# A two-layer decoder on one core: expert numbers kept in registers in the routed feed-forward, and another order of work in the joined last stage

## The diff under test

In the stage ff each engine loads all 40 expert numbers into registers before the loop: PE and ACT the first 20 ahead of the preparation for the last stage and the other 20 behind it, DVE all 40 ahead of its part `vector_keys`. The transfer that fills the sorted buffer in device memory now waits for the tokens to be loaded. In the stage tl ScalarE does the gates of the tiles 0 and 1 of unit v-1 at the end of step v, behind the token scalings and before `norm5`; DVE does `gated` of both tiles at the beginning of the next step; and the second half of the rounding of the wide layer (`quant_h`) is done by DVE in place of GpSimd.

```diff
             sp.wait_ge(filled, 2)
+            for u in range(U):
+                sp.wait_ge(x_ld[u], 16)
             sp.dma_start(x_sorted.rearrange("(n p) d -> p n d", p=P), xs[:]).then_inc(zeroed, 16)
...
+            pe.wait_ge(own, at("expert"))
+            expert_of = [pe.value_load(expert[0:1, n:n + 1], min_val=0, max_val=E - 1) for n in range(SLOTS // 2)]
             ahead.tensor(pe, ident, xps)
             pe.wait_ge(f_ld, 16 * len(experts))
-            pe.wait_ge(own, at("expert"))
+            expert_of += [pe.value_load(expert[0:1, n:n + 1], min_val=0, max_val=E - 1) for n in range(SLOTS // 2, SLOTS)]
...
             def outward(u):
-                ex = [pe.value_load(expert[0:1, 2 * u + t:2 * u + t + 1], min_val=0, max_val=E - 1) for t in range(2)]
...
-                                      w2[:, bass.ds(ex[t], 1), c * D:(c + 1) * D].rearrange("p a d -> p (a d)"),
+                                      w2[:, bass.ds(expert_of[2 * u + t], 1), c * D:(c + 1) * D].rearrange("p a d -> p (a d)"),
...
+            sc.wait_ge(own, at("expert"))
+            expert_of = [sc.value_load(expert[0:1, n:n + 1], min_val=0, max_val=E - 1) for n in range(SLOTS // 2)]
             ahead.scalar(sc, xps)
             sc.wait_ge(f_ld, 16 * len(experts))
-            sc.wait_ge(own, at("expert"))
+            expert_of += [sc.value_load(expert[0:1, n:n + 1], min_val=0, max_val=E - 1) for n in range(SLOTS // 2, SLOTS)]
             def first_weights(u):
-                ex = [sc.value_load(expert[0:1, 2 * u + t:2 * u + t + 1], min_val=0, max_val=E - 1) for t in range(2)]
...
             done("b1s", V.tensor_reduce(b1s[:], b1p[:], axis=AX.X, op=ALU.add))
+            expert_of = [dve.value_load(expert[0:1, n:n + 1], min_val=0, max_val=E - 1) for n in range(SLOTS)]
             ahead.vector_keys(dve, xps)
...
             def residual(u):
-                ex = [dve.value_load(expert[0:1, 2 * u + t:2 * u + t + 1], min_val=0, max_val=E - 1) for t in range(2)]
...
 # tail_stage, ScalarE, in step v
-                if unit(v - 2):
-                    gate(v - 2, 0)
-                    gate(v - 2, 1)
                 if unit(v - 3):
                     turn_h(v - 3, 0)
...
                     grow(v - 2)
                 if unit(v - 3):
                     norm7(v - 3)
+                if unit(v - 1):
+                    gate(v - 1, 0)
+                    gate(v - 1, 1)
                 if unit(v):
                     norm5(v)
...
 # tail_stage, VectorE
+            def quant_h(u, t):
+                k = u % 2
+                dve.wait_ge(hr_done, NT * u + t + 1)
+                past(dve, hT_mm, 2 * (u - 2) + t // 2 + 1)
+                V.tensor_scalar(hq[k][:, t, :], hr[k][:, t, :], ROUND, 127.0, ALU.subtract,
+                                ALU.min).then_inc(hq_done, 1)
...
                 if unit(v - 2):
                     gated(v - 2, 0)
+                    gated(v - 2, 1)
                 if unit(v - 1):
                     scale_x(v - 1)
                 if unit(v):
                     soften(v)
-                if unit(v - 2):
-                    gated(v - 2, 1)
...
                     residual5(v)
+                if unit(v - 2):
+                    quant_h(v - 2, 0)
+                    quant_h(v - 2, 1)
                 if unit(v + 1):
                     of_input(v + 1)
                 if unit(v):
                     shifted5(v)
+                if unit(v - 2):
+                    quant_h(v - 2, 2)
+                    quant_h(v - 2, 3)
...
 # tail_stage, GpSimd: quant_h and its four calls in step v are taken out
```

More of the change, by code:

```diff
@@ L1385, in _ @@
             A(df[:], df[:], ACT.Exp).then_inc(exp_done, 1)
+            sc.wait_ge(own, at("expert"))
+            expert_of = [sc.value_load(expert[0:1, n:n + 1], min_val=0, max_val=E - 1) for n in range(SLOTS // 2)]
             ahead.scalar(sc, xps)
             sc.wait_ge(f_ld, 16 * len(experts))
-            sc.wait_ge(own, at("expert"))
+            expert_of += [sc.value_load(expert[0:1, n:n + 1], min_val=0, max_val=E - 1) for n in range(SLOTS // 2, SLOTS)]
             def first_weights(u):
-                ex = [sc.value_load(expert[0:1, 2 * u + t:2 * u + t + 1], min_val=0, max_val=E - 1) for t in range(2)]
                 for t in range(2):
                     ahead_of(sc, h_mm, 2 * u + t - 3)
-                    A(w1t[u % 2][t][:], w1[:, bass.ds(ex[t], 1), :].rearrange("p a f -> p (a f)"),
+                    A(w1t[u % 2][t][:], w1[:, bass.ds(expert_of[2 * u + t], 1), :].rearrange("p a f -> p (a f)"),
                       ACT.Copy).then_inc(w1t_done, 1)
@@ L1513, in residual @@
             def residual(u):
-                ex = [dve.value_load(expert[0:1, 2 * u + t:2 * u + t + 1], min_val=0, max_val=E - 1) for t in range(2)]
                 for t in range(2):
                     n = 2 * u + t
-                    i = V.scalar_tensor_tensor(xb[u % 2][:, t, :], b2[:, bass.ds(ex[t], 1), :].rearrange("p a d -> p (a d)"),
+                    i = V.scalar_tensor_tensor(xb[u % 2][:, t, :], b2[:, bass.ds(expert_of[2 * u + t], 1), :].rearrange("p a d -> p (a d)"),
                                                xs[:, n, PM:PM + 1], xs[:, n, 0:D], ALU.mult, ALU.add)
@@ L2583, in weights @@
                                 ALU.mult).then_inc(norm_done, 1)
[L2585 to L2590, removed]
             power(irstd, imv, ivar, irstd_done, 0)
@@ L2602, in _ @@
                     biased(v + 1)
-                if unit(v - 2):
-                    quant_h(v - 2, 0)
                 if unit(v):
                     power(rstd5, mv5, var5, rstd5_done, v)
-                if unit(v - 2):
-                    quant_h(v - 2, 1)
                 if unit(v + 1):
                     power(irstd, imv, ivar, irstd_done, v + 1)
-                if unit(v - 2):
-                    quant_h(v - 2, 2)
-                    quant_h(v - 2, 3)
 def bf16_bits(a):
```

## What the kernel has to compute

```python
def _L0_ffn_ref(x, switch_w, switch_b, w1, b1, w2, b2):   # E, F = 8, 512
    t = x.reshape(-1, d)
    route_prob = jax.nn.softmax(t @ switch_w + switch_b, axis=-1)
    routes = jnp.argmax(route_prob, axis=-1)
    for e in range(n_experts):
        h = jax.nn.gelu(t @ w1[e] + b1[e])
        y = h @ w2[e] + b2[e]
        out = jnp.where((routes == e)[:, None], y, out)
    out = out * jnp.max(route_prob, axis=-1)[:, None]

def _act_quant(x):
    scale = 127.0 / jnp.clip(jnp.max(jnp.abs(x), axis=-1, keepdims=True), 1e-05)
    return jnp.clip(jnp.round(x * scale), -128.0, 127.0) / scale   # in value

def _L1_ffn_ref(x, w_gate, w_up, w_down):                 # 128 -> 512 -> 128
    gate = jax.nn.silu(_bitlinear(x, w_gate))             # _bitlinear: act_quant(x) @ weight_quant(w).T
    up = _bitlinear(x, w_up)
    return _bitlinear(gate * up, w_down)

x = _layernorm(x + _L0_attn_ref(...))     # stage mb
x = _layernorm(x + _L0_xattn_ref(...))    # stage xa
x = _layernorm(x + _L0_ffn_ref(...))      # stage ff
x = _layernorm(x + _L1_attn_ref(...))     # stage sa
x = _layernorm(x + _L1_xattn_ref(...))    # stage tl, first half
x = _layernorm(x + _L1_ffn_ref(...))      # stage tl, second half
```

## Baseline

| what | value |
|---|---|
| median of 3 runs | 1613.86 us (1608.05 to 1614.35) |
| the profiled execution: its time, its span | 1611.13 us, 1609.2 us |
| stage ff, main loop (20 units) | about 903 to 1015 us of the span |
| stretch 912 to 1010 us of it, 98 us: PE, DVE, ACT, POOL busy | 76.59, 59.92, 60.98, 46.82 us, granted clock 1.00 |
| stage tl | about 1394 to 1609 us of the span |
| tl: start of the token scalings (L2358) in three steps on the chain that ended last | 1464.73, 1486.10, 1508.29 us |
| tl: rounding of the wide layer on POOL, L2589, 128x512 each, x32 | 61.5 us busy, mean 1921 ns |

### Its profile

How to read it: one execution, slowest core, us unless ns; L and a number is a source line. 1 busy time by engine, 2 the same in 40 slices (tenths; PEclk the granted TensorE clock), 3 DMA queues, 4 the chain that set the end, 5 groups by cost and what they waited for, 6 DMA issues and landing times. The chain is left out here.

```text
span 1609.2 us, 23346 instructions
## 1 busy us (share of the span) xinstructions
PE 1231.3 (77%) x7412; PEld 710.3 (44%) x7442; DVE 1103.1 (69%) x2072; ACT 872.1 (54%) x1426; POOL 928.5 (58%) x963
## 2 busy tenths in 40 slices
PE   4689889989987398999863677269999999456542
PEld 2234433444432254566562576135555555234421
DVE  1699999989989336888815366456776766258772
ACT  3786687687684023444411466126666666346663
POOL 1688989989878302443415355286666661136664
PEclk9799999999999779999965899679999999755565
DMA  4131231231230300000064300100000000100000
GB/s 130 69 105 41 79 112 47 78 112 47 72 106 7 80 0 15 21 22 28 14 145 179 91 24 26 45 11 11 15 15 15 15 9 8 34 20 19 16 14 20
DMA packets 70442, 77.19 MB, mean 48 GB/s; under 512 B 9376, under 2 KB 59232, under 8 KB 69824
## 3 DMA queue, kind: packets, MB, share of 16 engines
q1 hardware_dynamic: 66880, 69.23, 14.3%
q0 software_dynamic: 2304, 4.79, 0.8%
q10 hardware_dynamic: 1152, 1.85, 0.3%
HBM read 59.71 MB, written 16.14 MB: 47 GB/s over the span
## 5 line engine op out<-in xcount | busy, mean ns | idle before, releaser
L656 POOL TENSOR_TENSOR mb_g<-mb_h,mb_crep 128x1024 f32<-128x1024 f32 x128 | 300.3, 2357 | 61.7 <-DVE mb_h L587 53.0
L587 DVE TENSOR_TENSOR_SCAN mb_h<-mb_dA,mb_dBx 128x1024 f32<-128x1024 f32 x128 | 291.4, 2276 | 9.4 <-issue 8.6
L350 PE MATMUL mb_yps<-mb_g,mb_ident 128*128 128x512 f32 x512 | 252.3, 617 | 28.3 <-POOL mb_g L656 28.2
L580 DVE TENSOR_TENSOR mb_dBx<-mb_du,mb_dBx 128x1024 f32<-128x1024 f32 x128 | 154.8, 1210 | 39.8 <-POOL mb_du L688 32.6
L460 ACT ACTIVATE mb_dA<-mb_dl,mb_a_neg 128x510 f32<-128x510 f32 x256 | 166.4, 710 | 24.1 <-DVE mb_h L587 23.8
L1933 DVE TENSOR_REDUCE sa_mx<-sa_mps 128x3 f32<-128x384 f32 x256 | 130.5, 551 | 54.7 <-PE sa_mps L1743 52.5
L1860 ACT ACTIVATE sa_p<-sa_sps 128x384 f32<-128x384 f32 x256 | 112.2, 493 | 95.5 <-PE sa_sps L1759 93.8
L350 PEld LDWEIGHTS mb_yps<-mb_g,mb_ident 128*128 128x128 f32 x512 | 97.6, 194 | 123.5 <-issue 69.5
L990 POOL TENSOR_TENSOR xa_e<-xa_e,xa_rc 128x1024 f32<-128x1024 f32 x32 | 60.2, 1902 | 113.6 <-DVE xa_rc L965 113.6
L337 PE MATMUL mb_dBx<-mb_bc,mb_sel 128*128 128x512 bf16 x234 | 73.7, 391 | 15.9 <-DVE mb_h L587 14.7
L2589 POOL TENSOR_SCALAR tl_hq<-tl_hr 128x512 bf16<-128x512 f32 x32 | 61.5, 1921 | 18.2 <-ACT tl_hr L2358 16.2
(11 more groups left out here) (369 smaller groups left out, 3024.5 us busy)
## 6 DMA issues: line engine op xcount, KB each, us to landing
mb_crep<-mb_c_rows SPq DMA_DIRECT2D x64, 512.0 KB, 4.0
ff_w<-ff_w_w SPq DMA_DIRECT2D x2, 2048.0 KB, 12.9
x_sorted<-ff_xs SPq DMA_DIRECT2D x1, 2640.0 KB, 17.9
ff_xs<-x_sorted SPq DMA_DIRECT2D x10, 264.0 KB, 5.3
mb_xt<-x SPq DMA_DIRECT2D x8, 256.0 KB, 4.2
x<-mb_xo SPq DMA_DIRECT2D x8, 256.0 KB, 2.3
xa_xt<-x SPq DMA_DIRECT2D x16, 128.0 KB, 2.1
x<-xa_xo SPq DMA_DIRECT2D x16, 128.0 KB, 1.8
```

Of the source, the lines that this page charges most:

```text
L350: m = pe.matmul(yps[:], ident[:], g[S % R][:, e, :], start=False, stop=(i == Q - 1 and e == 1))
L580: V.tensor_tensor(dBx[S % RP][:], du[j][:].unsqueeze(1).broadcast_to([P, 2, N]), dBx[S % RP][:], ALU.mult).then_inc(dBx_done, 1)
L587: V.tensor_tensor_scan(h[S % R][:].rearrange("p e n -> p (e n)"), dA[S % R][:].rearrange("p e b t -> p (e b t)"), dBx[S % RP][:].rearrange ...
L656: G.tensor_tensor(g[S % R][:], h[S % R][:], crep[:, 2 * i:2 * i + 2, :], ALU.mult).then_inc(g_done, 1)
```

## Measured

Run time went down by 1.1%.

The changed kernel takes 1595.12 us (median of 4 runs, 1592.94 to 1595.83) where the kernel before, on the same chip, takes 1613.08 us. The ratio is 0.9892 with a 95% interval of 0.9868 to 0.9916: 18 us faster, which is under 2% but outside the noise. The profiled execution has a span of 1591.1 us.

What follows compares the result with a forecast made beforehand. The prediction took VectorE to bound the routed loop and GpSimd's rounding to hold up the last stage's end. Its terms summed as 1613.9 - 14 (routed stage) - 9 (last stage) = about 1591 us, range 1577 to 1604.

Steps and rivals of the forecast that it cites:

- 14 us from the routed stage: Routed stage: about 20 us less in 20 units, 6 us given back for the hoisted loads, so 14 us less.
- 9 us from the last stage: Last stage: savings at the pipeline's end plus 1 us at the start, middle steps about cancelling: 9 us less.
- VectorE is the limit of the routed loop: Routed loop: 1.21 us of VectorE's loads leave a 5.53 us unit; it falls to 4.4 to 4.7 us, 20 us less.
- The 40 loads do not vanish: Ahead of the keys: VectorE's loads cost 12 to 24 us against 12.57 us of slack; 6 us given back.
- the forecast's case for the other side: Loop starts 15 us late, unit stays 5 us, eight last-stage steps lengthen 1.5 us each: 1623 us; slower by over 0.5%: 0.04.
- The later filling of the sorted buffer should end before the places are known.: Routed stage: filling the sorted buffer later should still finish before the places are known; no separate cost was given.
- In a middle step the rounding hardly sets the pace: Last stage, 21.5 us middle step: VectorE gains 1.7 us of rounding, loses its wait for gates; the two about cancel.
- At the end everything waits for the rounding: Pipeline end, last unit's scalings to residual: 12.1 us become about 8; the step before shortens 3 us, the one before that 1.
- 1 us at the start.: Start of the last stage: 1 us less, counted within the last stage's 9 us.

## Looking back

### Why the prediction was right in its sum and wrong in its terms

The forecast was 1591 us with a range of 1577 to 1604; 1595.1 us was measured. That the sum came out near is in part luck, two errors of opposite sign: 14 us from the routed stage, where the traces show 3.6 us, and 9 us from the last stage, where they show 15.3 us.

**Main cause of the outcome.** The kernel is 18 us faster because of the last stage. With the last stage's change alone the kernel took 1591.2 us against 1611.8 us, a ratio of 0.9887, which is that of the whole change (0.9892), and the stage fell from 201.7 to 186.6 us. Within it, with only the rounding of the wide layer moved from GpSimd to VectorE the stage fell by 9.7 us, with only the gates moved by 4.5 us; together 15.3 us in the changed kernel. The routed stage gained 23.0 us in its loop and lost 19.4 us ahead of it.

**"VectorE is the limit of the routed loop; without its two register loads a unit falls from 5.5 us to 4.4 to 4.7 us, 20 us less."** Right in mechanism, a little short in size. A unit takes 4.31 us, and the stretch from the first product on sorted tokens to the last scatter shrank by 23.0 us. The lower bound taken from TensorE (busy 4.3 us a unit, plus something) was too careful: in the changed loop TensorE is busy 56.45 of 60 us, 4.1 us a unit, and fits beside VectorE's list. VectorE works through a unit with one gap, 0.84 us for GpSimd's inverse deviation (one over the square root of the variance). With TensorE's and ScalarE's loads put back into the loop a unit still took 4.31 us, so of the three it was VectorE's loads alone that held the loop.

**"The 40 loads do not vanish; the keys had 12.6 us of slack; I give back 6 us."** This is the term that failed, by 13 us: the loop started 19.4 us later. The price of a load was at the upper bound of the forecast or just above it (0.3 to 0.6 us there, 25.57 us / 40 = 0.64 us on VectorE), and the forecast's case for the other side had 0.6. What was mis-sized was the series. The forecast saw that 20 more loads on TensorE and ScalarE follow behind the keys, but 6 us is what only its lowest price leaves: 12 us and 6 us less the slack of 12.57 us. Measured were 25.6 us of VectorE's loads, 5 us of keys and 13.8 us of TensorE's loads, one after another. Against them stood the 12.57 us in which TensorE had waited for the tokens and 6.18 us in which VectorE had waited for ScalarE ahead of the keys. The experiments show it: with VectorE's loads behind the keys the same loads run side by side and the stretch of the routed and the following stage is 11.2 us shorter than in the changed kernel (the kernel takes 1579.9 us); with TensorE's and ScalarE's loads back in the loop, where they cost nothing, it is 12.5 us shorter (the kernel takes 1577.4 us). Written in either of these ways the routed part brings 15 to 16 us and not 3.6.

**"The later filling of the sorted buffer should end before the places are known."** Right as far as the traces go: the first scatter began 38.5 us after the stage's first transfer before and 37.8 us after. The wait was not tried by itself.

**"In a middle step the rounding hardly sets the pace; VectorE's 1.7 us more and its lost wait cancel."** Wrong: the four middle steps together fell by 3.3 us. What was left out is what GpSimd's rounding did to VectorE while both ran. In the kernel before, VectorE's two small steps on the scale of the input, 4 and 8 numbers in a row, took 360 and 554 ns at the median, and with the rounding moved 169 and 135 ns. They lie on the way to the attention scores. This is 0.6 us a step, and with the rounding moved alone the first three of the four steps fell by 0.5 us each, all four by 1.6 us. With only the gates moved they fell by 0.2 us; the other 1.5 us came only with both together, and where they come from stays open. In the kernel before, in a middle step:

```profile
1471.74 3.92 POOL L2589 TENSOR_SCALAR tl_hq<-tl_hr 128x512 bf16<-128x512 f32 x2
...
1473.32 0.36 DVE L2472 TENSOR_SCALAR tl_am<-tl_am 128x4 f32<-128x4 f32 x1
...
1473.81 0.56 DVE L2476 TENSOR_TENSOR tl_gu<-tl_am,ah_wmean 128x8 f32<-128x8 f32 x1
```

Another small step is slow beside another GpSimd operation, in both kernels and in four of the eight units, here in the timeline of the changed kernel:

```profile
1455.41 1.26 POOL L2585 TENSOR_TENSOR tl_xb<-tl_x,tl_bo 128x512 f32<-128x512 f32 x1
...
1455.77 0.94 DVE L2502 TENSOR_SCALAR tl_ham<-tl_ham 128x4 f32<-128x4 f32 x1
```

It ends 0.04 us after GpSimd's operation (1456.71 and 1456.67), and without such a neighbour it takes 0.17 us. The Trainium skill, "SBUF — State Buffer", section "SBUF: two separate sides", says that VectorE and GpSimd share one pair of ports and that it is an exclusive lock held for a whole instruction; by that rule the trace agrees for this step, with 0.94 us against 0.17 us. It does not for the step of 0.56 us above: this one ended at 1474.37 us, while the second of the two roundings on GpSimd ran from 1473.74 to 1475.66 us. The measurement decides: what the neighbour costs is read from the durations. That port as the cause is argued from this, and no run isolates it.

**"At the end everything waits for the rounding: 12.1 us become about 8, the step before shortens by 3, the one before that by 1."** Right: 7.2 us measured for the sum of 8. The last wait fell from 12.1 to 8.7 us, the two steps before it from 17.1 and 18.2 to 14.7 and 16.8 us. With only the gates moved this stretch stayed at 51.4 us, with only the rounding moved it took 44.7 us.

**"1 us at the start."** Too small: 4.8 us. Before, in the first steps, ScalarE changed its table (1.28 us) and did the first gates only behind the token normalisation (`tl_x`). VectorE stood 3.71 us for the first of them, and its scale of the next input stood behind it:

```profile
1426.72 1.65 ACT L2339 ACTIVATE tl_x<-tl_r,tl_shift,tl_rstd 128x128 f32<-128x128 f32 x4 [2.06 <-DVE tl_shift L2465]
1428.39 1.28 ACT L2352 ACT_TABLE_LOAD   x1
1429.68 1.26 ACT L2352 ACTIVATE tl_gt<-tl_gps,tl_gu 128x512 f32<-128x512 f32 x2
1430.40 0.75 DVE L2490 SCALAR_TENSOR_TENSOR tl_hh<-tl_ups,tl_gu,tl_gt 128x512 f32<-128x512 f32 x1 [3.71 <-ACT tl_gt L2352]
```

Now the table and these gates come before the normalisation, while VectorE and GpSimd make the inverse deviation, and VectorE doesn't wait for them. With only the gates moved, 4.3 of the 4.5 us lay here. The forecast had looked at a middle step and at the end, and at the first steps not at all.

### What to carry to other kernels

Hoisting work out of a loop pays only on the engine that holds the loop up, and it has to land where that engine is idle and nobody waits: here 26 us of loads were put in front of a step that two other engines needed before their own loads, and 19 of the 23 us won in the loop went back. Before hoisting, write down the series that forms behind the hoisted block, not just its own length against the slack. And when two engines share work, look at the small instructions of one while the long ones of the other run: their durations beside each other say more than the busy shares.

### What the runs showed of the hardware

- A register load of one number from on-chip memory cost 0.61 to 0.64 us on VectorE in a series of 40 (24.54 and 25.57 us), about the 0.6 us it cost in the loop (1.21 us for two), and at most 0.53 us on ScalarE and 0.69 us on TensorE in a series of 20 (10.37 to 10.68 us, 13.76 us). A series is no cheaper than single loads. With all three engines loading from the same tile at once VectorE's series took 24.54 us and ScalarE's 10.68 us, against 25.57 and 10.37 us when VectorE loaded ahead of the others.
- In the loop the same loads cost TensorE and ScalarE nothing that could be measured: the unit took 4.31 us with them and 4.31 to 4.32 us without.
- GpSimd rounded 128x512 numbers in 1.92 us (mean of 32) and VectorE in 0.42 us (median of 32), 4.5 times faster. The Trainium skill, "GPSIMD Engine Reference", section "4.1 Engine selection", calls GpSimd's work on one input roughly line-rate; here the measurement differs and decides.
- Small VectorE steps took longer beside GpSimd's work: 128x4 numbers 360 ns (up to 561) against 169, 128x8 numbers 554 ns against 134. A reduction (676 ns) and a reciprocal (178 ns) at the same place did not change.
